# Three of 14 chunks per pair of images kept in DRAM instead of two, in an unrolled second pass with two-chunk transfers

**Profile.** The page is one execution under the profiler, slowest core; times in us unless marked ns, Lnnn a source line. Parts: engine busy times, 40 slices in busy tenths (PEclk is TensorE's granted clock), DMA queues, the critical chain, the costliest instruction groups (busy, mean ns, idle before and its releaser), DMA issues.

```text
span 2916.6 us, 47796 instructions
## 1 busy us (share of the span) xinstructions
PE 2743.2 (94%) x15044; PEld 1478.5 (51%) x15044; DVE 2620.0 (90%) x4292; ACT 2337.1 (80%) x2850; POOL 1660.6 (57%) x740
## 2 busy tenths in 40 slices
PE   2999999999999999999998999999999999999999
PEld 0555555555555555555554555555555555555554
DVE  7888888888888888888857999999999999999998
ACT  4767667766667667676665999999999999999998
POOL 3566565655656565655663555555555555555554
PEclk9999999999999999999999999999999999999999
DMA  7999889898988889888992999999999999999996
GB/s 264 254 243 238 228 225 244 237 239 224 248 239 229 230 223 248 239 241 216 251 235 96 313 338 319 323 341 333 318 327 340 331 319 327 338 332 316 331 340 215
DMA packets 794621, 794.39 MB, mean 272 GB/s; under 512 B 474704, under 2 KB 753360, under 8 KB 794576
## 3 DMA queue, kind: packets, MB, share of 16 engines
q1 hardware_dynamic: 794576, 793.84, 88.3%
HBM read 441.45 MB, written 234.88 MB: 232 GB/s over the span
## 4 chain that ended last, share of the span: by engine, by line
PE 41%; POOL 23%; issue 22%; DVE 9%; ACT 3%; DMA 1%; SPq 1%; DVEq 0%; POOLq 0%; ACTq 0%
PE g_ps L1006 22%; POOL arena L766 12%; POOL arena L763 11%; PE y_ps L992 6%; PE y_ps L994 6%; PE y_ps L993 6%; DVE x_stats L391 2%; DVE y_stats L449 2%; DVE arena L436 1%; DVE y_sb L467 1%; DMA arena<-arena 1%; ACT arena L879 1%; DVE y_sb L448 1%; DMA xbuf<-x 0%; DVE y_mv L455 0%
## 5 line engine op out<-in xcount | busy, mean ns | idle before, releaser
L1006 PE MATMUL g_ps<-arena 128*128 128x256 f16 (+2 forms) x4480 | 770.7, 324 | 1.2 <-DMA arena<-arena 1.1
L766 POOL TENSOR_TENSOR arena<-arena 128x896 f16<-128x896 f32 x192 | 417.7, 2175 | 581.1 <-DVE arena L644 581.1
L727 POOL TENSOR_TENSOR arena<-xbuf,arena 128x896 f16<-128x896 f32 (+1 forms) x160 | 467.9, 2924 | 438.6 <-ACT arena L806 425.9
L1006 PEld LDWEIGHTS g_ps<-arena 128*128 128x128 f16 x4480 | 443.5, 99 | 331.1 <-issue 22.5
L992 PE MATMUL y_ps<-arena,d_hi 128*128 128x448 f16 x1536 | 542.9, 353 | 0.0
L993 PE MATMUL y_ps<-arena,d_hi 128*128 128x448 f16 x1536 | 542.6, 353 | 0.0
L994 PE MATMUL y_ps<-arena,d_lo 128*128 128x448 f16 x1536 | 542.5, 353 | 0.0
L791 ACT ACTIVATE xbuf<-xbuf,coef 128x448 f32<-128x448 f32 (+1 forms) x640 | 529.8, 899 | 0.0
L391 DVE BATCH_NORM_STATS2 x_stats<-xbuf 128x6 f32<-128x448 f32 x896 | 488.2, 609 | 7.3 <-DMA xbuf<-x 7.3
L436 DVE TENSOR_TENSOR arena<-xbuf,arena 128x896 f16<-128x896 f32 (+1 forms) x160 | 318.6, 1992 | 67.1 <-ACT arena L806 60.5
L763 POOL TENSOR_TENSOR arena<-arena 128x896 f16<-128x896 f32 x192 | 362.8, 1890 | 22.0 <-ACT arena L893 22.0
(11 more groups left out here) (118 smaller groups left out, 4963.7 us busy)
## 6 DMA issues: line engine op xcount, KB each, us to landing
xbuf<-x SPq DMA_DIRECT2D x320, 896.0 KB, 6.8
out<-xbuf SPq DMA_DIRECT2D x224, 896.0 KB, 5.1
xbuf<-x SPq DMA_DIRECT2D x64, 1792.0 KB, 7.7
y_scratch<-y_sb SPq DMA_DIRECT2D x32, 896.0 KB, 7.7
y_sb<-y_scratch SPq DMA_DIRECT2D x32, 896.0 KB, 6.7
arena<-arena SPq DMA_TRANSPOSE x128, 10.0
arena<-conv SPq DMA_DIRECT2D x1, 511.5 KB, 9.8
hankel<-conv SPq DMA_DIRECT2D x1, 448.0 KB, 10.4
```

Of the source, the lines that this page charges most:

```text
L727: p.tensor_tensor(at[:, 1, LO_DVE:CT], xbuf[:, h, LO_DVE:, unit_cols(u)], at[:, 0, LO_DVE:CT], ALU.subtract).then_inc(lo1_ready, 1)
L766: p.tensor_tensor(split[:, r % SPLITS, 1, CH:CT], g2[:, r % 2, CH:], split[:, r % SPLITS, 0, CH:CT], ALU.subtract).then_inc(lo3_ready, 1)
L1006: return t.matmul(out, left, right, start=start, stop=False, skip_group_check=True)
```

**Old kernel.**

- profiled execution, its own time: 2918.52 us
- its span: 2916.6 us, 47796 instructions
- TensorE (PE) busy: 2743.2 us (94%)
- VectorE (DVE) busy: 2620.0 us (90%)
- ScalarE (ACT) busy: 2337.1 us (80%)
- GpSimd (POOL) busy: 1660.6 us (57%)
- DMA, whole span: 794.39 MB, mean 272 GB/s
- granted TensorE clock, mean: 0.985 of full speed

**Task.**

```python
# x: (32, 512, 56, 56) f32, groups of 16 channels; conv holds 512 + 511 taps
def _gn(v, G=32, eps=1e-5):
    g = v.reshape(B_, G, C_ // G, H_, W_)
    m = jnp.mean(g, axis=(2, 3, 4), keepdims=True)
    s = jnp.var(g, axis=(2, 3, 4), keepdims=True)
    return ((g - m) / jnp.sqrt(s + eps)).reshape(v.shape)

def _L0_conv_ref(x, conv, gamma, beta):
    idx = jnp.arange(IN_C)[None, :] + S * jnp.arange(OUT_C)[:, None]
    kernel = conv[:, 0, 0][idx]                     # a 512 x 512 Hankel matrix
    out = jnp.einsum('bchw,oc->bohw', x, kernel)
    mean = jnp.mean(out, axis=(0, 2, 3), keepdims=True)
    var = jnp.var(out, axis=(0, 2, 3), keepdims=True)
    out = (out - mean) * jax.lax.rsqrt(var + EPS)
    out = out * gamma[None, :, None, None] + beta[None, :, None, None]
    return jax.nn.relu(out)

x = x + _L0_conv_ref(_gn(x), conv, gamma, beta)
```

**Modification.** Chunks 5 and 6 of the first image and chunk 6 of the second image of each pair are now stored (l = 5, 6, 13 of 14), and 11 are formed in the second pass. The copy from PSUM to SBUF is made by ScalarE (`keep_y`), and bn_stats of a stored chunk reads that SBUF copy; TensorE and the seed wait for the copy, not for the count, where the bank held a stored chunk. Transfers of the second pass take neighbouring chunks together (eight "trips" a pair, six of them of two chunks), and its loop over pairs is unrolled. Three buffers, not two, hold the stored chunks in pass two. The covariance stays in its three PSUM banks for the whole pass, where it was added into SBUF once a pair. Small steps of the coefficients read PSUM copies.

```diff
-SPILLED = (4, 11)
-STORE_LAG = 4
-UNIT_CHUNKS = ((0, 1), (2,), (3,), (5, 6), (4,))
+SPILLED = (5, 6, 13)
+KEPT = ((1, 2), (2,))
+TRIPS = ((0, 1), (2, 3), (4,), (7, 8), (5, 6), (9, 10), (13,), (11, 12))
+TRIP_LAG = 2
+RELU_AT = (((0, 0),), ((0, 1),), ((0, 2),), ((0, 3),), ((1, 0),), ((1, 1),), ((1, 2),), ((1, 3),),
+           ((2, 0), (2, 1)), ((2, 2), (2, 3)), ())
+ADD_AT = {4: 0, 8: 1, 10: 2}
+UNIT_CHUNKS = ((0, 1), (4,), (5,), (2, 3), (6,))
-BLOCKS_AT = (((0, 1), (1, 2), (1, 2)), ((1, 1), (1, 1), (3, 0)))
+BLOCKS_AT = (((0, 1), (1, 2), (1, 2)), ((1, 1), (1, 1), (2, 1)))
...
+        def freed(j, h, d, place):
+            j0, h0, d0 = (j, h, d - 1) if d else (j + h - 1, 1 - h, DIRECTS - 1)
+            if d0 in KEPT[h0]:
+                return y_moved, kept(j0, h0, d0, place)
+            return y_counted, TILES * (2 * j0 + h0) + CT * d0 + place + 1
...
             def pair2(j, first=False, last=False):      # queue of transfers
-                for q in range(U):
+                for q in range(len(TRIPS)):
...
                     store_out(j, q)
+                    for l in TRIPS[RESULTS[q][0]]:
+                        if l in SPILLED and not last:
+                            load_y(j + 1, SPILLED.index(l))
+                    if q >= TRIP_LAG and not (first and q == TRIP_LAG):
+                        k, offset = RESULTS[q - TRIP_LAG]
...
+            for j in range(PAIRS):
+                pair2(j, first=j == 0, last=j == PAIRS - 1)
...
             def deviations(image):
-                link(v.tensor_tensor(dev[:, :], x_mv[:, :, 0], gm_ps, ALU.subtract))
-                v.tensor_tensor(dev2[:, :], dev[:, :], dev[:, :], ALU.mult).then_inc(dev2_ready, 1)
+                v.tensor_tensor(dev[:, :], x_mv[:, :, 0], gm_ps, ALU.subtract)
+                link(v.tensor_tensor(dev_ps, x_mv[:, :, 0], gm_ps, ALU.subtract))
+                v.tensor_tensor(dev2[:, :], dev[:, :], dev_ps, ALU.mult).then_inc(dev2_ready, 1)
...
             def count_y(j, h, row):
-                stored = d == DIRECTS - 1
-                if stored and row % CH == 0 and not begins(j, h):
-                    dve.wait_ge(y_out, 16 * m)
+                stored = d in KEPT[h]
                 for place in range(2 * (row % CH), 2 * (row % CH) + 2):
                     ot, ps = ORDER[place], banks[place][:, 0:N]
-                    dve.wait_ge(y_done, TILES * m + CT * d + place + 1)
                     if stored:
-                        v.tensor_copy(y_sb[:, 0, ot, :], ps).then_inc(y_moved, 1)
-                    v.bn_stats(y_stats[:, h, ot, d, :], ps).then_inc(y_counted, 1)
+                        dve.wait_ge(y_moved, kept(j, h, d, place))
+                    else:
+                        dve.wait_ge(y_done, TILES * m + CT * d + place + 1)
+                    v.bn_stats(y_stats[:, h, ot, d, :], y_sb[:, keep_slot(h, d), ot, :] if stored else ps).then_inc(y_counted, 1)
...
-            def sum_gram(j):
-                dve.wait_ge(gram_done, 2 * GRAMS * (j + 1))
...
-                for b, width in enumerate(GRAM_COLS):
-                    v.tensor_tensor(in_sum((b, 0), width), grams[b][:, 0:width], in_sum((b, 0), width),
-                                    ALU.add).then_inc(gram_summed, 1)
...
-                    if l - 1 in SPILLED:
-                        add_spilled(j, l - 1)
+                    if r in ADD_AT:
+                        add_spilled(j, SPILLED[ADD_AT[r]])
...
+            def keep_y(j, h, row):                      # ScalarE
+                d, m = row // CH, 2 * j + h
+                slot, first = keep_slot(h, d), type(j) is int and j == 0
+                for place in range(2 * (row % CH), 2 * (row % CH) + 2):
+                    act.wait_ge(y_done, TILES * m + CT * d + place + 1)
...
+                    a.copy(y_sb[:, slot, ORDER[place], :], banks[place][:, 0:N]).then_inc(y_moved, 1)
...
             def gram(j, h, i, blocks):
-                opening = h == 0 and i == 0 and 0 in blocks
-                if opening and not begins(j):
-                    pe.wait_ge(gram_summed, len(grams) * j)
+                opening = begins(j, h) and i == 0 and 0 in blocks
...
             def both(j, h, row):
                 if not (begins(j, h) and d == 0):
-                    pe.wait_ge(y_counted, TILES * m + CT * (d - 1) + place + 1)
+                    pe.wait_ge(*freed(j, h, d, place))
...
-            with pe.Fori(1, PAIRS - 1) as j:            # the same on every engine, pass two
-                pair2(j)
-            pair2(PAIRS - 1, last=True)
+            for j in range(1, PAIRS):
+                pair2(j, last=j == PAIRS - 1)
```

More of the change, by code:

```diff
@@ L43, in conv_block_kernel @@
     YS = 2
-    YT = NSP // YS
     SPLITS = 4
@@ L54, in conv_block_kernel @@
     BLOCKS = W2 // P
-    assert W2 % P == 0 and SPILLED == tuple(h * NCH + UNIT_CHUNKS[DIRECT[-1]][0] for h in range(2))
+    KEEPS = [(h, d) for h in range(2) for d in KEPT[h]]
+    assert W2 % P == 0 and SPILLED == tuple(h * NCH + UNIT_CHUNKS[DIRECT[d]][0] for h, d in KEEPS)
     assert all(sum(a + b for a, b in at) == BLOCKS for at in BLOCKS_AT)
[L58 to L68, removed]
+    assert CT == 4 and FORMED[:2] == [0, 1] and len(RELU_AT) == NF
+    TRIP_OF = {l: trip for trip, ls in enumerate(TRIPS) for l in ls}
+    RESULTS = [(len(TRIPS) - 1, -1)] + [(trip, 0) for trip in range(len(TRIPS) - 1)]
+    assert sorted(TRIP_OF) == list(range(U)) and TRIPS[-1] == tuple(FORMED[-2:])
+    assert all(ls[0] // NCH == ls[-1] // NCH for ls in TRIPS)
     pairs = "(j h) (t p) s -> j h p t s"
@@ L110, in conv_block_kernel @@
         gram_sum = y_sb[:, 1].rearrange("p t n -> p (t n)")
+        Y2_AT = GW + CT * N + SPLITS * DW
+        y2_slots = [y_sb[:, 0]] + [arena[:, Y2_AT + i * CT * N:Y2_AT + (i + 1) * CT * N].rearrange("p (t n) -> p t n", t=CT)
+                                   for i in range(NSP - YS)] + [y_sb[:, 1]]
+        assert Y2_AT + (NSP - YS) * CT * N <= 3 * GW + SW + 3 * DW
         g2 = arena[:, 0:GW].rearrange("p (i t n) -> p i t n", i=2, t=CT)
@@ L168, in conv_block_kernel @@
         ybar_ps = stat_ps[:, 0:CT * B].rearrange("p (t b) -> p t b", t=CT)
-        gm_ps, var_ps, t0_ps, t1_ps, t2_ps = [stat_ps[:, CT * i:CT * (i + 1)] for i in range(5)]
+        gm_ps, var_ps, t0_ps, t1_ps, t2_ps, dev_ps, scale_ps = [stat_ps[:, CT * i:CT * (i + 1)] for i in range(7)]
         moments_ps = stat_ps[:, 0:2 * CT].rearrange("p (a t) -> p a t", a=2)
@@ L212, in conv_block_kernel @@
         y_counted = sem("y_counted")
-        y_out = sem("y_out")
+        y_out = [sem(f"y_out_{i}") for i in range(YS)]
         dve_link = sem("dve_link")
@@ L217, in conv_block_kernel @@
         bn_ready = sem("bn_ready")
-        y_back = [sem(f"y_back_{i}") for i in range(YS)]
+        y_back = [sem(f"y_back_{i}") for i in range(NSP)]
         coef2_ready = sem("coef2_ready")
@@ L235, in conv_block_kernel, with bank2 @@
         added_spill = sem("added_spill")
-        out_done = [sem(f"out_done_{i}") for i in range(U)]
+        x_back = [sem(f"x_back_{i}") for i in range(len(TRIPS))]
+        out_done = [sem(f"out_done_{i}") for i in range(len(TRIPS))]
         block = ctx.enter_context(nc.Block())
         ORDER = [0, 2, 1, 3]
-        def bank2(r, place):
-            return banks2[(CT * r + place) % NBANK2]
+        def bank2(n, place):
+            return banks2[(CT * n + place) % NBANK2]
         def cols(k):
@@ L253, in unit_split, with keep_slot, kept, trip_place @@
             return d_split[DIRECT.index(u)] if u in DIRECT else g_split
+        def keep_slot(h, d):
+            return KEEPS.index((h, d)) % YS
+        def kept(j, h, d, place):
+            return CT * (NSP * j + KEEPS.index((h, d))) + place + 1
+        def freed(j, h, d, place):
[3 more added lines that the diff above has]
+            return y_counted, TILES * (2 * j0 + h0) + CT * d0 + place + 1
+        def trip_place(trip):
+            first, last = TRIPS[trip][0], TRIPS[trip][-1]
+            return first // NCH, slice(first % NCH * N, (last % NCH + 1) * N)
+        def x_arrival(j, l):
+            if j == 0:
+                return x_in[l // NCH][l % NCH], 16
+            return x_back[TRIP_OF[l]], 16 * j
         def begins(j, h=0):
@@ L262, in _, with load_x @@
         def _(sp):
[L265 to L273, removed]
+            def load_x(h, k):
+                sp.dma_start(xbuf[:, h, :, cols(k)], x_v[0][h][:, :, cols(k)]).then_inc(x_in[h][k], 16)
             def load_unit(m, u):
@@ L316, in _ @@
                                                g_split[:, 1].rearrange("p t n -> p (t n)")).then_inc(lo_turned[i], 16)
+                    if u == 0 and m and 1 in KEPT[1 - m % 2]:
+                        store_y(m - 1, 1)
                     if u == 2 and m:
[L318 to L337, removed]
@@ L363, in _, with load_y @@
[L363 to L370, removed]
+                        store_y(m - 1, 2)
+            for d in KEPT[1]:
+                store_y(B - 1, d)
```

(115 more changed lines are left out.)

105 lines of the change are left out of this document (40 added, 65 removed).

**After the run.** The edit saved 3.0% of the run time.

The changed kernel takes 2830.75 us (median; 2828.45 to 2835.62), the kernel before 2919.72 us: a ratio of 0.9698, interval 0.9681 to 0.9715, 89 us less. The forecast was 2798 us, 2750 to 2850.

A forecast was written before the change was run, and what follows sets the result against it. Pass two was taken as bound by nearly full TensorE, VectorE and ScalarE, with TensorE in pass one waiting for VectorE's count. 2919.5 - 75 (pass two) - 45 (pass one) = 2799.5 us; predicted 2798 us, 2750 to 2850.

The forecast's parts named there:

- Pass two is paced by the engines' work per chunk, and a pair falls to 79 us: Pass two: 11 formed chunks at 6.75 us plus three stored at 1.6 make 79 us a pair, saving 75 us over 16 pairs.
- Transfers may become the limit (the way to 2995 us): Pass two: 31 chunks a pair take 86.4 us at 329 GB/s, 46 us more; with ScalarE's copies delaying pass one, 2995 us; slower 0.05.
- VectorE loses copies, the sum of the covariance and "some small waits", about 4 us an image; half of TensorE's 2.7 us of idle time comes back, 45 us: Pass one: VectorE sheds roughly 4 us an image; TensorE, idle before the "both" product, regains 1.4 us an image, 45 us.
- ScalarE is 70% busy, so six copies an image of 0.52 us cost it little: Pass one: copies moved to ScalarE add 3.1 us an image on an engine 70% busy that itself waits 137 us for TensorE.

**Why the prediction was right, and which terms were off.**

The time, 2830.75 us, lies in the range of 2750 to 2850 us, and the direction was the likely one; but the gain was forecast at 120 us and is 89. The causes, as the runs show them step by step: the kernel before takes 2919.2 us; with the small coefficient steps reading PSUM, and nothing else, 2845.0; with ScalarE making the copies of two stored chunks on top of that, 2895.3; with all of the change but twelve chunks formed in pass two, 2899.5; with all of it, 2830.8. So the main cause of the gain is that pass two forms 11 chunks a pair instead of 12: 68.8 us, of which 64.6 lie in pass two itself. In pass one two large effects, -74.2 and +50.3 us, cancel for the most part, and about 20 us are left (2919.2 - 2899.5).

- **Pass two is paced by the engines' work per chunk, and a pair falls to 79 us.** Right. The pair went from 83.6 to 79.3 us where undisturbed (11 chunks at 6.6 to 7.2 us and three times 1.7 us for a stored one). With twelve chunks formed, unrolled and in large transfers, it took 83.8 us, and the whole kernel 68.8 us more. The term was put at 75 us; the part after the first chunk of pass two is 61.1 us shorter, since the pair gained 4.4 us, not up to 5, and several pairs took 79.6 to 81.5 us, and in each of these ScalarE had waited up to 0.9 us for the load of a stored chunk (17 to 19 us from issue to landing in the changed kernel's profile).
- **Transfers may become the limit (the way to 2995 us).** They did not. With one transfer per chunk the kernel took 2836.6 us at a DMA share of 0.96; with two-chunk transfers 2830.8 at 0.92, and only 1.8 us of the difference lie in pass two.
- **VectorE loses copies, the sum of the covariance and "some small waits", about 4 us an image; half of TensorE's 2.7 us of idle time comes back, 45 us.** This is the step that failed, and the time came out in the range by luck, because two errors cancelled. VectorE lost 140 us of work in 1100 us, even more than the forecast had it, but TensorE's idle time in that stretch went only from 62 to 57 us. Up to the first chunk of pass two 28.9 us were won in the changed kernel's profile, 22 to 23 in those of two kernels with the same pass one. The small waits were the great term: a VectorE step on 128x4 values with two SBUF inputs took up to 3.56 us, in 14 of 32 cases over 3.5, to the end of a GpSimd instruction that had begun just before it, and TensorE, idle for 3.94 us behind it, ran at a granted clock of 0.64 over the next 4.7 us. With these steps alone reading one operand from PSUM the time fell by 74.2 us. In the changed kernel, the same steps put back to SBUF cost 3.2 us, no more than the spread: there the long stall stays away, the step taking at most 1.08 us. The change also splits the GpSimd instruction that the step had met into two halves; whether that or the shifted times keep the stall away is open.
- **ScalarE is 70% busy, so six copies an image of 0.52 us cost it little.** Wrong, and the larger miss. ScalarE had the time for the work. But in the timeline a copy waits up to 2.8 us for TensorE's product, while a normalisation of 4.2 us, whose values TensorE needs next, stands behind it in ScalarE's order. Moving the copies of two chunks there cost 50.3 us; moving all three back to VectorE made the changed kernel 90.5 us faster, 2740.2 us, with TensorE busy for 1099.5 of 1100 us. That these copies cost the time is shown; that it is their place in the order is read from the rows, as no run put them at another place on ScalarE.

The Trainium skill, "SBUF — State Buffer", section "SBUF: two separate sides", says that VectorE with two SBUF inputs and a GpSimd instruction that reads SBUF take one shared port pair in turn, the later waiting for the whole of the other. This case's traces agree: the step ended within 0.01 us of the GpSimd instruction with two SBUF inputs (3.55 us), and took 0.16 us beside a like instruction when one input was in PSUM.

Not settled: what in the changed pass one, other than the copies and the steps that read PSUM, helps. With VectorE making the copies a pair of images there takes 85.42 us (the square root that comes once an image starts at 585.94 and, two images on, at 671.36 us), against 88.27 us in the kernel before with only the coefficient steps reading PSUM (561.13 to 649.40). The covariance left in PSUM, the order of its blocks and GpSimd's halved instructions are all in that difference and were not tried apart.

**What to carry to other kernels.**

Look for tiny instructions with durations far over their size: one VectorE step of 128x4 values, once in 14 of the 16 pairs of images, held back a TensorE that was 94% busy, and the minimum, median and maximum of its line show it. Before moving work to an engine with a low busy share, ask where in that engine's order it will wait, and what stands behind it: here 48 us of copies on an engine with over 270 us to spare in 1100 cost the kernel 50 us, as their waits for TensorE's product held up what TensorE needed next. Test the parts of a change alone and in place: the same part was worth 74 us on one kernel and 3 on the other.

**What was not expected of the hardware.**

- A 128x4 VectorE step with two SBUF inputs took 0.16 to 3.56 us, the long ones ending with a GpSimd instruction that had begun just before; with one input in PSUM it took 0.16 us in all 32 cases.
- After TensorE's idle time of 3.94 us the granted clock was 0.64 over 4.7 us, in a stretch that was otherwise at 1.00; removing that idle time raised the mean of the stretch from 300 to 1400 us from 0.97 to 1.00. With these steps reading PSUM and ScalarE making the copies of two chunks, the kernel idled about as long in that stretch as the kernel before (61 against 62 us), but in waits of at most 1.1 us, and its mean was 1.00.
- The DMA engines reached a share of 0.99 in pass one, with transposes among the transfers, while TensorE was busy for 1099.5 of 1100 us: this traffic cost TensorE next to nothing.
- Rows of two chunks instead of one moved the same 355 to 358 GB/s at a DMA share of 0.92 instead of 0.96.
